# Layer-two message sweep: when ScalarE's square root table is asked for, and at which operations VectorE and GpSimd wait

## The chip, the cores and the metric

The kernel runs on one core of a Trainium2 chip. The metric is the device time of one execution in microseconds, median of the runs. TensorE (PE in the profile) multiplies matrices, VectorE (DVE) and ScalarE (ACT) work element by element, GpSimd (POOL) issues the gathers, SyncE (SP) issues the other transfers.

## The reference

A graph of 3125 nodes with 16 features and 103125 edges goes through four layers, each followed by a layer norm of the input plus the layer's output: a mean of edge attributes, a relational layer with 8 relations, a hyperbolic relational layer with 230 relations, and a layer with edge attributes. The change touches the third one, which the kernel calls "l2". Its heart:

```python
h_tan = log_map_zero(h_hyper, c)                                 # c = 0.01
msg_tan = jnp.einsum('ei,eio->eo', h_tan[src], rel_weight[etype])
msg_tan = msg_tan + rel_emb[etype]
msg = exp_map_zero(msg_tan, c)      # tanh(sqrt(c) n) * v / (sqrt(c) n), n = sqrt(max(sum(v*v), MIN_NORM))
lam = 2.0 / (1.0 - c * jnp.sum(msg * msg, axis=-1) + EPS)
wl = w * lam
numer = jax.ops.segment_sum(wl[:, None] * msg, dst, num_segments=N)
denom = jax.ops.segment_sum(wl, dst, num_segments=N) + EPS
```

So each edge's message needs a sum of squares, a square root, a tanh and a reciprocal, and then the messages are summed by their target node.

## The kernel before, in words

The edges, sorted by target, are laid out in 806 columns of 128 edges. 13 columns are a group, and there are 62 groups. The sweep goes through them in pairs of two buffer sets (s = 0, 1). The helper `pairs` writes the first two groups out, puts the following ones into a loop whose body has two groups, and writes the last two out again (for TensorE, VectorE and ScalarE). At the turn of that loop an engine runs branch and register instructions (L468).

For 8 of the 13 columns, GpSimd gathers the finished messages with an indirect DMA from a table in memory into `rows` (L687), one DMA a column. For the other 5, TensorE picks node features and relation weights with one-hot matrices that VectorE compares out of keys (`src_chunk` L1046, `rel_chunk` L1050, called between the steps of `scaled`), and VectorE multiplies and sums them.

The work for group g, engine by engine. All order is by semaphores: `then_inc` on an instruction, `wait_ge` before another.

- VectorE, in `group` (L1223): it loads the column of the group before (`group_at`, L1156), waits until the select of the group before (`s_ready`, L1227) and the scatter two groups before (`s_used`, L1229) are done, then runs `own_messages`: four times a product (L1137) and a sum (L1125) for the 5 own columns, and at the end a wait for its own four sums (`s_roww`, L1143). Then `keep` (L1090), a product for the next group; `square_sums`: the sum of squares (L1023) and the clamp (L1024); the second `keep`; two sums for the next group (L1110); `add_group` (L1150), which adds TensorE's sums of group g-1 into SBUF; and `scaled` (L1026), a chain of small steps on 128x13 values that starts with the reciprocal L1032 once tanh is there, each step waiting for the one before (`step`, L1018), with the compares for group g+2 as fillers. It ends with the multiply of the rows by their factor (L1042), which increments `s_msg`. Then the small one-hot L1008 and the select L1255, which increments `s_ready`.
- ScalarE, in `hyperbolic`: it waits for the own messages (`s_roww`) and the gathered rows, squares them (L782), waits for the clamp (`s_norm`), takes the root (L784), then tanh (L786); then `lane_hots` for group g+1: 13 activations (L749) and one over all of them (L755). The compiler puts an ACT_TABLE_LOAD before a function whose table isn't there; the trace puts it down to the function's line. Root and tanh have one each per group.
- TensorE: the relation rows of group g+1 (L1706), the node features of group g+2 (L1692, after the compares of group g+2), then the scatter of group g (L1672, after the select and the lane one-hot).
- GpSimd: before the gathers of group g it waits for the select of group g-2 (`s_ready`, g-1) and for the rows of that group to have landed.

Of the kernel before, what the change touches and what calls it, by code (L numbers as in the profile page):

```python
# [29 lines left out]
ACT = mybir.ActivationFunctionType  # L30
# [92 lines left out]
def build(nc, x, dst, src, src_flat, dst_flat, first_flat, tile_first, tile_first0, attr16, attr8, rel230, rel8, m1, root1, b1, m2,  # L123
# [15 lines left out]
    with ctx:  # L139
        def sb(name, shape, dt=F32):  # L140
            return ctx.enter_context(nc.sbuf_tensor(name, shape, dt))
# [28 lines left out]
        hot_wide = sb("hot_wide", [P, NB0])  # L170
        h_row = sb("h_row", [P, 2, ON_CHIP["l2"], F])
        part_r = sb("part_r", [P, RC])
        hot_window = sb("hot_window", [P, 2, MAX_ON, WPC])
        sq_e = sb("sq_e", [P, G, D])
        msg = sb("msg", [P, 2, G, D + 1])
# [216 lines left out]
        s_roww = sem("message_on_chip_ready")  # L392
        s_msg = sem("scaled_message_ready")
        s_sq = sem("message_squares_ready")
        s_evac = {ph: sem(f"group_sums_added_{ph}") for ph in ("l1a", "l1b", "l2")}
        s_sumread = sem("sums_read")
        s_norm = sem("squared_norms_ready")
# [262 lines left out]
        @block.gpsimd  # L660
        def _(pool):
            nc.gpsimd.iota(count[:, :], [[1, 2 * P]], base=0, channel_multiplier=0,
                           allow_small_or_imprecise_dtypes=True)
            nc.gpsimd.iota(lane[:, :], [[1, P]], base=0, channel_multiplier=0, allow_small_or_imprecise_dtypes=True)
            nc.gpsimd.iota(part[:, :], [[0, 1]], base=0, channel_multiplier=1,
                           allow_small_or_imprecise_dtypes=True)
            nc.gpsimd.iota(part_c[:, :], [[P, CHUNKS]], base=-KEY0, channel_multiplier=1,
                           allow_small_or_imprecise_dtypes=True)
            nc.gpsimd.iota(count_c[:, :], [[1, BLK8]], base=-HALF8, channel_multiplier=0,
                           allow_small_or_imprecise_dtypes=True).then_inc(s_iota, 1)  # L670
            pool.wait_ge(s_iota, 1)
            nc.gpsimd.memset(weights_big[P // 2:P, (TAB + D) // 2:], 0.0).then_inc(s_wzero, 1)
            pool.wait_ge(s_wzero, 1)
            pool.wait_ge(s_violation, 1)
            nc.gpsimd.partition_all_reduce(flag[:, 1:2], flag[:, 0:1], P, RMAX).then_inc(s_allviol, 1)

            def gather(ph, table, row=gather_row, dim=D):

                tiles = G - ON_CHIP.get(ph, 0)
                for g in range(NG):  # L680
                    s, i = g % 2, g // 2
                    if g >= 2:
                        pool.wait_ge(s_ready[ph], g - 1)
                        pool.wait_ge(s_landed[ph][s], 16 * tiles * i)
                    for k in range(tiles):
                        t = g * G + k
                        nc.gpsimd.indirect_dma_start(  # L687
                            out=rows[:, s, k, 0:dim], out_offset=None, in_=table,
                            in_offset=bass.IndirectOffsetOnAxis(ap=row[:, t:t + 1], axis=0),
                        ).then_inc(s_landed[ph][s], 16)  # L690
                pool.wait_ge(s_landed[ph][0], 16 * tiles * NG // 2)
                pool.wait_ge(s_landed[ph][1], 16 * tiles * NG // 2)

            pool.wait_ge(s_index, 1)
            pool.wait_ge(s_written, 16)
            gather("l1a", x_table)
            pool.wait_ge(s_hst, 32)
            gather("l1b", h_table, src_node, H1)


            pool.wait_ge(s_tangent, 1)

            def operand(w, s, i):
                if later(w):
                    pool.wait_ge(s_tabps, 8 * (w - 1))
                nc.gpsimd.tensor_copy(stat[:, s, :], tan_stack_T[:, bass.ds(w, 1), :].rearrange("p o e -> p (o e)")
                                      ).then_inc(s_stat, 1)
            windows(pool, operand)
            pool.wait_ge(s_index, 2)
            pool.wait_ge(s_tabst[0], 16 * (NW // 2 + 1))  # L710
            pool.wait_ge(s_tabst[1], 16 * (NW // 2))
            gather("l2", t_table)
            pool.wait_ge(s_table, 2)

            def split(q, h):
                n = (SUB[h][1] - SUB[h][0]) * D
                pool.wait_ge(s_silu, 2 * q + 2)
                nc.gpsimd.tensor_tensor(left_l3[h][:, 0:n], msg_l3[h][:, 0:n], part_l3[h][0][:, 0:n], ALU.subtract  # L718
                                        ).then_inc(s_rest, 1)
                pool.wait_ge(s_rest, q + 1)  # L720
                nc.gpsimd.tensor_copy(part_l3[h][1][:, 0:n], left_l3[h][:, 0:n]).then_inc(s_mid, 1)
                pool.wait_ge(s_mid, q + 1)
                nc.gpsimd.tensor_tensor(part_l3[h][2][:, 0:n], left_l3[h][:, 0:n], part_l3[h][1][:, 0:n], ALU.subtract
                                        ).then_inc(s_tail, 1)

            for g in range(NG):
                split(2 * g, 0)
                split(2 * g + 1, 1)
# [3 lines left out]
        def _(act):  # L732
# [42 lines left out]
            function(s_["c"][:, :], s_["b"][:, :], ACT.Sqrt, scale=C)  # L775
            function(s_["d"][:, :], s_["c"][:, :], ACT.Tanh)

            def hyperbolic(g, s, i):

                act.wait_ge(s_roww, NSW * (g + 1))  # L780
                act.wait_ge(s_landed["l2"][s], 16 * (G - ON_CHIP["l2"]) * (i + 1))
                nc.scalar.activation(sq_e[:, :, :], rows[:, s, :, 0:D], ACT.Square).then_inc(s_sq, 1)  # L782
                act.wait_ge(s_norm, g + 1)
                nc.scalar.activation(col["z"][:, :], col["ssc"][:, :], ACT.Sqrt, scale=C).then_inc(s_tanh, 1)  # L784
                act.wait_ge(s_tanh, 2 * g + 1)
                nc.scalar.activation(col["t"][:, :], col["z"][:, :], ACT.Tanh).then_inc(s_tanh, 1)  # L786

            def hyperbolic_and_lanes(g, s, i):
                hyperbolic(g, s, i)
                if has_next(g):  # L790
                    lane_hots(2, "l2", g + 1, 1 - s)
            act.wait_ge(s_sumread, 2)
            act.wait_ge(s_used["l1b"], NG)
            act.wait_ge(s_lanehot["l1b"], NG)
            lane_hots(2, "l2", 0, 0)
            pairs(act, hyperbolic_and_lanes, tail=2)
            function(s_["c"][:, :], s_["b"][:, :], ACT.Sqrt)
            function(s_["d"][:, :], s_["c"][:, :], ACT.Sqrt)
# [55 lines left out]
        def _(dve):  # L854
# [171 lines left out]
            def scaled(s, g, i):  # L1026

                v = rows[:, s, :, 0:D]
                if has_next(g, 2):
                    lanes_free("l2", g + 2, s, i + 1)  # L1030
                dve.wait_ge(s_tanh, 2 * g + 2)
                step(g, 2, V.reciprocal(col["rz"][:, :], col["z"][:, :]), lambda: src_chunk("l2", s, 0))  # L1032
                step(g, 3, V.tensor_tensor(col["u"][:, :], col["t"][:, :], col["rz"][:, :], ALU.mult), lambda: src_chunk("l2", s, 1))
                step(g, 4, V.scalar_tensor_tensor(col["a"][:, :], col["u"][:, :], -C, col["u"][:, :], ALU.mult, ALU.mult),
                     lambda: src_chunk("l2", s, 2))
                step(g, 5, V.tensor_tensor(col["a"][:, :], col["a"][:, :], col["ss"][:, :], ALU.mult), lambda: rel_chunk(s, 0))
                step(g, 6, V.tensor_scalar(col["q"][:, :], col["a"][:, :], 1.0 + EPS, None, ALU.add),
                     lambda: rel_chunk(s, 1).then_inc(s_hotT["l2"], 1))
                step(g, 7, V.reciprocal(col["q"][:, :], col["q"][:, :]), lambda: own_column("l2", g + 2, s))
                V.tensor_scalar(msg[:, s, :, D], col["q"][:, :], 2.0, None, ALU.mult)  # L1040
                step(g, 8, V.scalar_tensor_tensor(col["f"][:, :], col["q"][:, :], 2.0, col["u"][:, :], ALU.mult, ALU.mult))
                V.tensor_tensor(msg[:, s, :, 0:D], v, bc(col["f"], D), ALU.mult).then_inc(s_msg, 1)  # L1042

            def src_chunk(ph, s, c):
# [85 lines left out]
            def own_messages(g, s):  # L1130
# [9 lines left out]
                    if m:  # L1140
                        message_of(g, s, m - 1)
                message_of(g, s, NSW - 1)
                dve.wait_ge(s_roww, NSW * (g + 1))  # L1143

            def add_group(ph, g, s, off):

# [65 lines left out]
            def messages_of(ph, near_path):  # L1212
# [10 lines left out]
                def group(g, s, i):  # L1223
                    if not_first(g):
                        if near_path:
                            off = group_at(g - 1)
                        dve.wait_ge(s_ready[ph], g)  # L1227
                    if later(g):
                        dve.wait_ge(s_used[ph], g - 1)  # L1229
                    if ph == "l2":  # L1230
                        own_messages(g, s)
                    if ph == "l2":
# [7 lines left out]
                        if near_path and not_first(g):  # L1240
                            add_group(ph, g - 1, 1 - s, off)
                        scaled(s, g, i)
                        val = msg[:, s, :, :]
                    else:
                        dve.wait_ge(s_landed[ph][s], 16 * (G - on) * (i + 1))
# [841 lines left out]
```

## Time and profile before

| | us |
|---|---|
| median of 3 runs (lowest to highest) | 2996.43 (2995.28 to 2996.64) |
| profiled execution | 2994.64 |
| its span | 2992.8 |

Busy time in the span: TensorE 2566.3 us (86%), VectorE 2266.1 (76%), ScalarE 1820.1 (61%), GpSimd 1545.0 (52%). The span runs from the first to the last recorded instruction; the 1.8 us around it are start and end. A timeline row gives start, length, engine and line of one instruction or of several merged ones (x45), and in brackets the engine's idle time before it and who ended it. DVEq and ACTq are an engine's queue: register, branch and semaphore instructions, which it handles between and beside its operations.

### The profile page before, as it was taken

How to read it: one execution, taken by the hardware profiler on the slowest of the kernel's cores; microseconds unless marked ns; L12 is line 12 of the kernel's file. 1: busy time of each engine (PE TensorE's matmuls, PEld its weight loads, DVE VectorE, ACT ScalarE, POOL GpSimd, SP SyncE). 2: the span in 40 equal slices, each digit the busy share in tenths (PEclk: the TensorE clock that was granted, in tenths of full speed). 3: DMA queues.
4: the chain of work that ended last, by engine and by line, in shares of the span. 5: the costliest groups of instructions: out<-in, count | busy, mean ns of one | idle time of the engine just before them, and what ended most of it. 6: DMA issues, size and time to landing. Idle time of an engine off the chain costs nothing.

```text
span 2992.8 us, 79206 instructions
## 1 busy us (share of the span) xinstructions
PE 2566.3 (86%) x26124; PEld 2178.0 (73%) x26125; DVE 2266.1 (76%) x5453; ACT 1820.1 (61%) x3904; POOL 1545.0 (52%) x1710
## 2 busy tenths in 40 slices
PE   0759999996999999995768889898886699999995
PEld 0649999993788888885338888898885566666662
DVE  8876666664777777773558888888885699999995
ACT  0027777761455555540337777777773699999990
POOL 0017777771667777770026666666661144444440
PEclk9979999997999999997989999999997799999998
DMA  4013211111222211110871111111112122222220
GB/s 161 0 28 82 48 37 37 37 31 45 49 45 47 47 33 33 30 25 10 349 300 37 33 36 33 36 33 36 32 32 74 68 95 92 93 95 91 91 74 4
DMA packets 126910, 191.45 MB, mean 64 GB/s; under 512 B 44660, under 2 KB 103500, under 8 KB 123128
## 3 DMA queue, kind: packets, MB, share of 16 engines
q1 hardware_dynamic: 85176, 176.32, 18.2%
q0 software_dynamic: 41664, 14.30, 4.9%
q8 instruction: 31, 0.51, 0.1%
q14 instruction: 39, 0.32, 0.0%
HBM read 141.04 MB, written 49.47 MB: 64 GB/s over the span
## 4 chain that ended last, share of the span: by engine, by line
DVE 32%; PE 26%; issue 17%; POOL 9%; DMA 8%; ACT 5%; DVEq 3%; ACTq 0%; SPq 0%; POOLq 0%
PE acc L1692 14%; POOL rows L687 9%; DVE edge_keys L1563 7%; PE acc L1672 7%; DMA rows<-x_table,gather_row 4%; DVE big L1584 4%; DVE rows L1125 3%; DMA t_table<-big 3%; DVE big L1602 2%; ACT L784 2%; DVE big L1137 2%; DVE moving L1177 1%; PE acc L1874 1%; PE acc L1850 1%; DVE big L1046 1%
## 5 line engine op out<-in xcount | busy, mean ns | idle before, releaser
L1692 PE MATMUL acc<-big 128*128 128x144 bf16 (+1 forms) x10044 | 908.9, 254 | 133.4 <-DVE big L1050 95.5
L1692 PEld LDWEIGHTS acc<-big 128*128 128x128 bf16 x10044 | 796.1, 103 | 226.2 <-issue 98.9
L749 ACT ACTIVATE node_work<-count,edge_keys 128x128 bf16<-128x128 f32 x2418 | 725.6, 387 | 35.4 <-PE acc L1672 15.6
L687 POOL DMA_INDIRECT rows<-t_table,gather_row x496 | 477.1, 962 | 257.3 <-issue 130.0
L1672 PE MATMUL acc<-select,hot_lane 128*128 128x32 f32 (+2 forms) x4836 | 573.0, 277 | 22.5 <-DVE select L1255 21.9
L1672 PEld LDWEIGHTS acc<-select,hot_lane 128*128 128x128 f32 x4836 | 562.3, 194 | 29.3 <-issue 27.5
L687 POOL DMA_INDIRECT rows<-h_table,src_node x434 | 448.4, 1033 | 214.0 <-issue 120.6
L755 ACT ACTIVATE hot_lane<-node_work 128x1664 f32<-128x1664 bf16 x186 | 296.0, 1591 | 420.7 <-PE acc L1672 418.5
L687 POOL DMA_INDIRECT rows<-x_table,gather_row x372 | 358.4, 964 | 270.8 <-DMA x_table<-xc 157.8
L1672 PE MATMUL acc<-big,edge_keys 128*128 128x400 bf16 x2418 | 430.6, 333 | 21.7 <-DVE edge_keys L1563 21.6
L1090 DVE TENSOR_TENSOR big<-acc,hot_window 128x432 f32<-128x432 f32 (+2 forms) x496 | 295.4, 604 | 186.5 <-PE acc L1692 159.4
L1672 PEld LDWEIGHTS acc<-big,edge_keys 128*128 128x128 bf16 x2418 | 230.1, 98 | 187.5 <-issue 33.1
L718 POOL TENSOR_TENSOR edge_keys<-msg,edge_keys 128x112 f32<-128x112 f32 x124 | 145.9, 1176 | 393.0 <-ACT edge_keys L813 393.0
L1706 PE MATMUL acc<-big 128*128 128x136 bf16 x3720 | 253.3, 234 | 0.0
L1706 PEld LDWEIGHTS acc<-big 128*128 128x128 bf16 x3720 | 248.6, 105 | 0.0
L826 ACT ACTIVATE node_space<-count_c,src_blk 128x400 bf16<-128x400 bf16 x434 | 231.8, 614 | 3.0 <-DVE moving L1541 3.0
L1110 DVE TENSOR_REDUCE rows<-big 128x48 f32<-128x432 f32 (+1 forms) x372 | 219.2, 617 | 0.0
L1563 DVE TENSOR_TENSOR edge_keys<-edge_keys 128x896 bf16<-128x896 bf16 x372 | 213.4, 627 | 0.0
L1046 DVE TENSOR_SCALAR big<-big,part_c 128x896 bf16<-128x896 bf16 (+2 forms) x558 | 207.8, 410 | 6.2 <-DMA big<-rel_rows 6.1
L1008 DVE TENSOR_TENSOR hot_small<-count,edge_keys 128x26 f32<-128x26 f32 x248 | 45.8, 185 | 174.8 <-DMA rows<-x_table,gather_row 147.0
L834 ACT ACTIVATE big<-node_space 128x2800 bf16<-128x2800 bf16 x62 | 157.0, 2533 | 0.0
L1137 DVE TENSOR_TENSOR big<-acc,h_row 128x408 f32<-128x408 f32 x248 | 121.2, 509 | 39.3 <-DVE select L1255 26.2
(339 smaller groups left out, 3112.7 us busy)
## 6 DMA issues: line engine op xcount, KB each, us to landing
t_table<-big SPq DMA_DIRECT2D x25, 1840.0 KB, 6.5
hot_lane<-near_rows SPq DMA_DIRECT2D x62, 416.0 KB, 3.5
hot_lane<-window_rows SPq DMA_DIRECT2D x62, 416.0 KB, 3.5
big<-lane_rows SPq DMA_DIRECT2D x62, 224.0 KB
big<-lane_rows SPq DMA_DIRECT2D x62, 192.0 KB, 3.2
big<-lane_rows SPq DMA_DIRECT2D x62, 160.0 KB
big<-rel_rows SPq DMA_DIRECT2D x62, 160.0 KB
rows<-t_table,gather_row POOLq DMA_INDIRECT x496
```

The costliest lines, as they stand in the source:

```text
L687: nc.gpsimd.indirect_dma_start(out=rows[:, s, k, 0:dim], out_offset=None, in_=table, in_offset=bass.IndirectOffsetOnAxis(ap=row[:, t:t + 1 ...
L749: last = nc.scalar.activation(lane_far[:, k * P:(k + 1) * P], count[:, 0:P], ACT.Abs, scale=-1.0, bias=dst_key[:, bass.ds(g * G + k, 1)])
L755: nc.scalar.activation(hot_lane[:, s, :, :].rearrange("p k e -> p (k e)"), lane_far, ACT.Relu, bias=1.0, scale=-1.0).then_inc(s_lanehot[ph ...
L826: last = nc.scalar.activation(away[:, k * BLK8:(k + 1) * BLK8], count_c[:, :], ACT.Abs, scale=-1.0, bias=src_blk8[:, bass.ds(g * G + k, 1)])
L1046: return V.tensor_scalar(hot_T[ph][s][c], lane_row[ph][s], part_c[:, c:c + 1], None, ALU.is_equal)
L1090: V.tensor_tensor(picked(ph, s, j), gathered(ph, s, j).rearrange("p t (d w) -> p t d w", w=WPC), hot_window[:, s, k0:k1, :][:, :, None, :] ...
L1110: V.reduce_sum(to, picked(ph, s, j), AX_X).then_inc(s_row[ph], 1)
L1137: V.tensor_tensor(times_w(m, k1 - k0), selected(m).rearrange("p t (o i) -> p t o i", i=F), h_row[:, s, k0:k1, :][:, :, None, :].to_broadca ...
L1563: last = V.tensor_tensor(spread[h][i][:, 0:n * P].rearrange(by, l=LO8, d=D), hot_low[h][:, 0:n * P].rearrange(by, l=LO8, d=D), part_l3[h][ ...
L1672: return M.matmul(to, lanes, mv, start=False, stop=False, skip_group_check=True)
L1692: last = M.matmul(to[:, k - k0, :], hot_T[ph][s][c][:, k * P:(k + 1) * P], x_part[ph][i][:, c * XW[ph]:(c + 1) * XW[ph]], start=(c == 0 an ...
L1706: last = M.matmul(to[:, k - k0, :], hot_R[s][c][:, k * P:(k + 1) * P], w_sel[i][:, at0:at0 + WX], start=(c == 0 and i == 0), stop=(c == RC ...
```

## The change

A tile `warm` of one column and a semaphore `s_warm` are new. ScalarE executes one Sqrt activation on `part` into `warm` after the lane one-hot of each group (`ask_root`), for group 0 before the sweep. On VectorE three waits change place in layer two. The wait for the own sums (`s_roww`) goes from the end of `own_messages` to before the multiply L1042. The waits for the earlier select (`s_ready`) and scatter (`s_used`) go from the start of the group to behind `scaled`, in front of L1008. GpSimd's gathers of group g wait for the multiply of group g-2 (`s_msg`) and no longer for its select. The other layers keep their waits.

```diff
+        warm = sb("warm", [P, 1])
...
+        s_warm = sem("square_root_table_asked")
...
                     if g >= 2:
-                        pool.wait_ge(s_ready[ph], g - 1)
+                        pool.wait_ge(s_msg if ph == "l2" else s_ready[ph], g - 1)
...
+            def ask_root(n):
+
+                if not_first(n):
+                    act.wait_ge(s_warm, n)
+                nc.scalar.activation(warm[:, :], part[:, 0:1], ACT.Sqrt).then_inc(s_warm, 1)
+
...
                 hyperbolic(g, s, i)
                 if has_next(g):
                     lane_hots(2, "l2", g + 1, 1 - s)
+                    ask_root(g + 1)
...
             lane_hots(2, "l2", 0, 0)
+            ask_root(0)
             pairs(act, hyperbolic_and_lanes, tail=2)
...
+                dve.wait_ge(s_roww, NSW * (g + 1))
                 V.tensor_tensor(msg[:, s, :, 0:D], v, bc(col["f"], D), ALU.mult).then_inc(s_msg, 1)
...
                 message_of(g, s, NSW - 1)
-                dve.wait_ge(s_roww, NSW * (g + 1))
...
                             off = group_at(g - 1)
-                        dve.wait_ge(s_ready[ph], g)
-                    if later(g):
+                        if ph != "l2":
+                            dve.wait_ge(s_ready[ph], g)
+                    if later(g) and ph != "l2":
                         dve.wait_ge(s_used[ph], g - 1)
...
                         scaled(s, g, i)
+                        if not_first(g):
+                            dve.wait_ge(s_ready[ph], g)
+                        if later(g):
+                            dve.wait_ge(s_used[ph], g - 1)
                         val = msg[:, s, :, :]
```

## Rows read from the trace of the kernel before

**Rows 1.** One line's instructions (L782, square): count, shortest/median/longest ns, first and last start.

```profile
L782 ACT ACTIVATE sq_e<-rows x62: 375/376/379, 1568.7 to 2269.4; 128x208 f32<-128x208 f32 x62
```

**Rows 2.** Timeline of ScalarE, two groups: start, length, line, idle time before.

```profile
1879.04 0.38 ACT L782 ACTIVATE sq_e<-rows 128x208 f32<-128x208 f32 x1 [2.40 <-DVE rows L1125]
1879.44 1.28 ACT L784 ACT_TABLE_LOAD   x1
...
1880.73 0.21 ACT L784 ACTIVATE e_z<-e_ssc 128x13 f32<-128x13 f32 x1
...
1882.26 0.21 ACT L786 ACTIVATE e_t<-e_z 128x13 f32<-128x13 f32 x1
...
1891.05 0.38 ACT L782 ACTIVATE sq_e<-rows 128x208 f32<-128x208 f32 x1 [3.15 <-DVE rows L1125]
```

**Rows 3.** Timeline of VectorE, the first of these groups.

```profile
1878.24 0.77 DVE L1125 TENSOR_REDUCE rows<-big 128x16 f32<-128x272 f32 x2
...
1879.31 0.61 DVE L1090 TENSOR_TENSOR big<-acc,hot_window 128x432 f32<-128x432 f32 x1 [0.30 <-DVE rows L1125]
...
1879.84 0.36 DVE L1023 TENSOR_REDUCE e_ss<-sq_e 128x13 f32<-128x208 f32 x1
1880.23 0.17 DVE L1024 TENSOR_SCALAR e_ssc<-e_ss 128x13 f32<-128x13 f32 x1
...
1881.64 0.29 DVE L1150 TENSOR_TENSOR moving<-moving,acc 128x136 f32 x1
...
1882.60 0.24 DVE L1032 RECIPROCAL e_rz<-e_z 128x13 f32<-128x13 f32 x1 [0.67 <-ACT e_t L786]
```

**Rows 4.** Waits in the sweep (1580 to 2260 us): us in total, times, longest.

```profile
ACT sq_e L782 <- DVE rows L1125: 159.2, 60, 3.2
...
POOL rows L687 <- DVE select L1255: 97.5, 59, 1.8
...
DVE big L1137 <- DVE select L1255: 26.2, 58, 0.6
```

**Rows 5.** Chain of waits, VectorE at two group starts: start, length, what.

```profile
1874.20 0.02 DVEq L1254
...
1874.27 0.63 DVE select L1255
...
1875.19 0.07 DVE big L1137
...
1886.39 0.30 DVEq L1156
...
1886.74 0.02 DVEq L1229
...
1886.81 0.05 DVEq L1132
...
1887.10 0.07 DVE big L1137
```

**Rows 6.** One line's instructions between 1873 and 1878 us (L1156, register load).

```profile
L1156 DVEq TENSOR_LOAD <-group_off x1: 306/306/306, 1874.4 to 1874.4; - x1
```

**Rows 7.** Timeline of TensorE: its three blocks of a group, the first one twice.

```profile
1873.37 4.62 PE L1692 MATMUL acc<-big 128*128 128x144 bf16 x45 [2.18 <-DVE big L1050]
...
1877.88 3.04 PE L1672 MATMUL acc<-select,hot_lane 128*128 128x34 f32 x26
...
1880.75 3.72 PE L1706 MATMUL acc<-big 128*128 128x136 bf16 x60
...
1884.97 2.98 PE L1692 MATMUL acc<-big 128*128 128x144 bf16 x45 [0.50 <-DVE big L1050]
```

**Rows 8.** One line's instructions (L813, silu of the last layer).

```profile
L813 ACT ACTIVATE msg<-rows x124: 267/282/298, 2361.1 to 2924.5; 128x112 f32<-128x112 f32 x62, 128x96 f32<-128x96 f32 x62
...
L813 ACT ACT_TABLE_LOAD  x1: 1283/1283/1283, 2359.8 to 2359.8; - x1
```

**Rows 9.** One line's instructions in the sweep (L1046, compares).

```profile
L1046 DVE TENSOR_SCALAR big<-big,part_c x177: 303/377/591, 1583.5 to 2252.2; 128x640 bf16<-128x640 bf16 x177
```

## The prediction

> **What bounds the kernel now.** I read the page first, then the lines of the layer-two sweep, the timelines of ScalarE and VectorE for neighbouring groups, the waits ranked, and last the chain of waits at the group boundaries. The page gives no engine over 90% for the whole program, so shares decide nothing; the reader is to look in the sweep for a loop of hand-overs that closes on itself.
>
> The sweep handles 62 groups; their squares start between 1568.7 and 2269.4 us [rows 1], so one group takes 700.7 / 61 = 11.49 us. The loop is ScalarE square, VectorE sum, ScalarE root, table load, tanh, VectorE scaling and select, VectorE own messages, next square. In the group at 1879.04 [rows 2] the square ends at 1879.42, a table load runs from 1879.44 to 1880.72, and the root follows at 1880.73. VectorE had its input ready at 1880.23 + 0.17 = 1880.40 [rows 3]. So in that stretch the wait that ends last is the table load, by 0.33 us, and VectorE's result the one behind it. Then a second load (L786) between the root and tanh, tanh until 1882.26 + 0.21 = 1882.47 [rows 2], and VectorE, idle since 1881.93, goes on at 1882.60 [rows 3]. ScalarE itself has a pause: before the square at 1891.05 it is idle for 3.15 us, before the one at 1879.04 for 2.40 us [rows 2]. It sums to 159.2 us over 60 groups [rows 4]. POOL has 97.5 / 59 = 1.65 us idle per group while it waits for the select [rows 4], and its rows are needed about a group later, so its earlier start by itself buys nothing.
>
> **Part 1: the root's table asked for in the pause.** Per group a load of 1.28 us and an activation on one column are put behind the one-hot. The nearest price for the activation is the root on 13 columns, 0.21 us [rows 2]; 0.15 to 0.25 bounds it. The load has to start without the next group's data: it does, since today's L784 load starts 0.02 us after the square, 0.96 us before its input exists [rows 2, 3]. The ask takes 1.28 + 0.02 + 0.21 = 1.51 us of a pause of 2.40 or 3.15 us, so 0.8 us is left and the cost on the path is nothing; were the pause shorter than 1.51, every further tenth would go on the path. That the square may run with the root's table in place, and one-hots too, is shown only for the tanh table here; if not, more loads appear (second rival). The load itself costs the same in both places.
>
> With the load out of the way, the root waits for VectorE: product (L1090), row sum, clamp. Here the third edit joins in: the wait for own sums moves from in front of L1090 to the multiply that needs it. L1125 ends at 1878.24 + 0.77 = 1879.01 and L1090 starts at 1879.31 [rows 3]. Without the wait it follows as e_ss follows L1090, 0.08 us before the end of the previous one, at 1878.93; it ends at 1879.54 and e_ss may start at 1879.46. The square ends at 1879.42, and a hand-over between these engines takes 0.03 (L1125 to the square) to 0.13 us (tanh to L1032) [rows 2, 3]. I take 1879.48. From e_ss to the clamp's end it is 0.56 us [rows 3], so 1880.04, and the root at 1880.12 with half a hand-over. Gain 1880.73 - 1880.12 = 0.61 us. Lower end: L1090 is not earlier, the root starts at 1880.45, gain 0.28; upper end: shortest hand-overs, 0.67. VectorE's other work between (products, own rows, add to the sums) ended at 1881.64 + 0.29 = 1881.93, 0.67 us before L1032 [rows 3]; it comes about 0.36 us earlier, L1032 0.61, so 0.4 us of cover stays. Over 62 groups: 62 x 0.61 = 37.8 us.
>
> The Trainium skill ("ScalarE: Activation LUTs", What ACT_TABLE_LOAD costs) gives 1283 ns for the load and about 1380 ns more for a drain, 2.66 us for each switch. The trace agrees with the first number and not with the second: the activation stands 0.01 us after the load's end [rows 2]. The sum goes by the trace; the page's price is a rival below.
>
> **Part 2: waits for select and for the sums used, at the group's start.** The waits view puts 26.2 us over 58 groups in front of L1137 down to the select [rows 4]. The chain says that most of that is VectorE's own queue. In the groups at the loop's turn the queue runs through branch, a register load of 0.30 us at 1886.39 (L1156), an event instruction at 1886.74, and the register work of three later waits, until L1137 starts at 1887.10 [rows 5]: 0.71 us from the load, all of it after the select's dispatch and none waiting for it. Only the slot of L1229, 0.07 us, goes away. In the group inside the body the load starts at 1874.4 [rows 6], 0.13 us after the select at 1874.27; add 0.71 - 0.07 and L1137 could start at 1875.04 instead of 1875.19 [rows 5]: 0.15 us. Bounds: nothing; or the whole idle time, 26.2 us (an engine cannot gain more than it waited). I take 31 x 0.15 + 29 x 0.07 = 6.7 us, by the queue rows, which are nearer than the sum of the idle time.
>
> **Part 3: where the waits go.** One more wait stands in front of the last multiply (L1042), in a chain in which each step waits for the one before. The select, which has two waits, is preceded by an event instruction (L1254) at 1874.20, 0.07 us ahead of the select at 1874.27 [rows 5]. So the added one costs 0.08 us, between 0 (if its register work hides) and 0.2 (two instructions): -5.0 us. Its semaphore has long been reached. Behind it on VectorE stand L1008 and the select, and for the select TensorE waits. The two waits moved in front of L1008 cost nothing: they are processed while L1042 runs (0.38 us), and their semaphores belong to the select of the group before and the scatter two groups before. If that cover failed they would cost up to 0.15 us a group. POOL now waits for L1042 and not the select, 0.8 us earlier; its issue order is the same, and the rows it writes are free since L1042 was their last reader.
>
> **What is late next.** TensorE. The add of the earlier group's sums (L1150, 1881.64) needs the scatter that ends at 1877.88 + 3.04 = 1880.92 [rows 3, 7]. It comes at about 1881.2 relative to TensorE's start, so a cover of 0.2 to 0.3 us remains, and the 0.4 us before L1032 stands behind it. Nothing charged.
>
> **Sum.** 37.8 + 6.7 - 5.0 = 39.5 us. The profiled execution took 2994.64 us (span 2992.8), so 2955.1; the median of the runs stands 1.8 us above it: 2957.
>
> **Rivals.**
> - *The queue at the group's start vanishes too.* The 26.2 us of [rows 4] go entirely: 37.8 + 26.2 - 5.0 = 59 us, 2937. Against it: at the turn nothing waits for the select. Chance 0.10.
> - *The table comes back.* The saved state isn't carried round the loop, and a load stands before the root again. For all groups the gain is 6.7 - 5.0, about 2 us: 2995; for the first of each pair only, about half, 2976. Against it: silu runs 124 times in a loop of the same form with one load [rows 8]. Chance 0.07, a third of it at 2976.
> - *TensorE becomes the bound.* One of its three blocks takes 4.62 us after an idle time of 2.18 us, against 2.98 when the idle time is short. With 3.04 and 3.72 us for the other two [rows 7], less their overlap of 0.2, its cycle would be 11.2 us if every group had it: gain 0.3 x 62 = 18 us, 2978. Against it: a shorter cycle shortens the idle time. Chance 0.08.
> - *The drain of the skill's page.* As a mechanism: the ask holds ScalarE 1.38 us longer, 2.9 us in a pause of 2.4, so in half the groups the square is late by 0.5 us: 16 us of the gain lost, 2973. Nothing of it shows behind today's loads. Chance 0.03.
> - *Slower: gathers against the one-hots.* The compares of L1046 take 303 to 591 ns [rows 9]; POOL's gathers, shifted by 0.8 us, fall on them. Price 0.2 us each, five a group; from the point where more than three of five are hit, the 0.64 us gained are gone. All five: +1.0 - 0.64 = 0.4 us, 62 times 25 us: 3022. Against it: POOL already issues all through this stretch, every 1.24 us, and the median is 377. Chance 0.04.
>
> **Numbers.** Forecast 0.68, for itself 2943 to 2970 (its costs' ends: gain 0.4 to 0.85 us a group). A difference under 0.2%, 6 us, is no change here. Faster: 0.68 + 0.10 + 0.08 + 0.03 and the half-load case 0.02, with a little off for sizes: 0.91. Same: 0.05, the full-load case. Slower: 0.04. The range 2941 to 2977 leaves out the first rival's end, the full-load case and the slower one.
>
> **What would show it.** The L784 load stands under the ask's line and starts right behind L755, 62 loads of each kind remain; the root starts 1.05 to 1.1 us after the square (now 1.69); L1090 directly behind L1125; L1137 in the body 0.77 us after the select's start (now 0.92), at the turn 1.15 (now 1.22); L1042 0.1 us after L1041; ScalarE's idle time before the square still 0.8 us or more. Wrong if loads are more than 124, if L1032 waits for VectorE's own work or TensorE, or if L1046's mean rises.

## The result and the profile after

The changed kernel takes 2952.38 us (median of 4 runs, 2952.11 to 2952.80), the one before 2996.41 us (median of 4 here). The ratio is 0.9852, 95% interval 0.9839 to 0.9865: 44 us less. The forecast was 2957, its range 2941 to 2977. The profiled execution took 2952.11 us (span 2950.3), 42.5 us less than the one before.

The line of the square, as in [rows 1]: the distance from the first to the last is 656.7 us in place of 700.7, so 10.77 us a group in place of 11.49, 44 us in all. The sweep starts 2 us later than before, in stages that come before it and that the change doesn't touch.

```profile
L790 ACT ACTIVATE sq_e<-rows x62: 360/377/378, 1570.8 to 2227.5; 128x208 f32<-128x208 f32 x62
```

ScalarE's timeline after, to be laid beside [rows 2]. The reader is to see three things: no table load between square and root, a wait of 0.65 us there instead (for VectorE's clamp), and the load with its one-column activation in the pause, which still has 0.85 to 1.67 us left.

```profile
1861.85 0.38 ACT L790 ACTIVATE sq_e<-rows 128x208 f32<-128x208 f32 x1 [0.85 <-DVE rows L1136]
...
1862.87 0.21 ACT L792 ACTIVATE e_z<-e_ssc 128x13 f32<-128x13 f32 x1 [0.65 <-DVE e_ssc L1034]
...
1863.10 1.28 ACT L794 ACT_TABLE_LOAD   x1
...
1864.39 0.21 ACT L794 ACTIVATE e_t<-e_z 128x13 f32<-128x13 f32 x1
...
1870.05 1.28 ACT L784 ACT_TABLE_LOAD   x1
...
1871.34 0.20 ACT L784 ACTIVATE warm<-part 128x1 f32<-128x1 f32 x1
...
1873.22 0.38 ACT L790 ACTIVATE sq_e<-rows 128x208 f32<-128x208 f32 x1 [1.67 <-DVE rows L1136]
```

VectorE after, beside [rows 3]: the product L1101 now starts 0.09 us before its predecessor's end (1861.82), and in front of the inverse 0.35 us of waiting are left of 0.67.

```profile
1861.05 0.77 DVE L1136 TENSOR_REDUCE rows<-big 128x16 f32<-128x272 f32 x2
1861.73 0.60 DVE L1101 TENSOR_TENSOR big<-acc,hot_window 128x432 f32<-128x432 f32 x1
...
1862.26 0.37 DVE L1033 TENSOR_REDUCE e_ss<-sq_e 128x13 f32<-128x208 f32 x1
1862.66 0.17 DVE L1034 TENSOR_SCALAR e_ssc<-e_ss 128x13 f32<-128x13 f32 x1
...
1864.71 0.24 DVE L1042 RECIPROCAL e_rz<-e_z 128x13 f32<-128x13 f32 x1 [0.35 <-ACT e_t L794]
```

The waits of the sweep after (1580 to 2220 us), beside [rows 4]. ScalarE's pause has shrunk from 159.2 to 64.5 us. In front of L1148 no wait for the select is left, and still 14.6 us over 29 groups, which the view now calls "issue": VectorE's own queue at the loop's turn.

```profile
ACT sq_e L790 <- DVE rows L1136: 64.5, 60, 1.7
ACT e_z L792 <- DVE e_ssc L1034: 39.3, 60, 0.7
...
DVE e_rz L1042 <- ACT e_t L794: 19.5, 59, 0.5
DVE big L1148 <- issue: 14.6, 29, 0.6
```

The chain after at a group's start inside the body, beside [rows 5]: the multiply L1053 starts 0.03 us behind the end of L1051 (0.03 to 0.04 us before), though it has one wait more; L1148 starts 0.72 us after the select (1875.19 - 1874.27 = 0.92 before).

```profile
1878.28 0.21 DVE e_f L1051
...
1878.52 0.04 DVE msg L1053
...
1879.10 0.07 DVE select L1270
1879.17 0.03 issue
1879.20 0.31 DVEq L1166
...
1879.82 0.07 DVE big L1148
```

To see all groups and not two, I took the times between these instructions out of the timelines of each kernel (28 to 31 groups of either kind, 1590 to 2240 us). Means in us; "body" is the group inside the loop's body, "turn" the one behind the branch:

| | square to root | root to inverse | inverse to last multiply | select to L1137 | L1137 to next square | group |
|---|---|---|---|---|---|---|
| before, body | 1.69 | 1.77 | 2.43 | 0.93 | 3.85 | 11.25 |
| before, turn | 1.69 | 1.87 | 2.49 | 1.23 | 3.94 | 11.79 |
| after, body | 1.02 | 1.78 | 2.51 | 0.71 | 3.97 | 10.56 |
| after, turn | 1.04 | 1.84 | 2.47 | 1.13 | 3.94 | 11.00 |

(0.58 us from the multiply to the select is the same in all.) The root's part is 0.66 us a group, the rest of the gain under 0.15.

### The profile page after: what moved, and what is told of

Its sections match the earlier page's. It is cut to its first block, busy times and chain, and to the rows that moved or that the text cites. A ratio compares the mean times of both kernels' runs of the same rounds, so it can differ in the third digit from the quotient of the medians.

```text
span 2950.3 us, 79296 instructions
## 1 busy us (share of the span) xinstructions
PE 2534.6 (86%) x26124; PEld 2146.8 (73%) x26125; DVE 2269.5 (77%) x5453; ACT 1832.7 (62%) x3966; POOL 1531.3 (52%) x1710
## 4 chain that ended last, share of the span: by engine, by line
DVE 35%; PE 26%; issue 17%; POOL 8%; DMA 7%; DVEq 4%; ACT 2%; ACTq 0%; SPq 0%; POOLq 0%
PE acc L1707 14%; POOL rows L689 8%; DVE edge_keys L1578 7%; PE acc L1687 7%; DVE big L1599 4%; DMA rows<-x_table,gather_row 4%; DVE rows L1136 3%; DMA t_table<-big 3%; DVE big L1617 2%; DVE big L1148 2%; DVE big L1101 1%; DVE moving L1187 1%; PE acc L1889 1%; PE acc L1865 1%; DVE big L1057 1%
## 5 line engine op out<-in xcount | busy, mean ns | idle before, releaser
L1707 PE MATMUL acc<-big 128*128 128x144 bf16 (+1 forms) x10044 | 890.1, 251 | 119.8 <-DVE big L1061 83.9
L1707 PEld LDWEIGHTS acc<-big 128*128 128x128 bf16 x10044 | 776.4, 101 | 213.1 <-issue 89.3
L689 POOL DMA_INDIRECT rows<-t_table,gather_row x496 | 499.2, 1006 | 191.8 <-issue 134.3
L689 POOL DMA_INDIRECT rows<-h_table,src_node x434 | 411.6, 948 | 246.6 <-issue 115.0
L1101 DVE TENSOR_TENSOR big<-acc,hot_window 128x432 f32<-128x432 f32 (+2 forms) x496 | 295.0, 603 | 170.0 <-PE acc L1707 159.2
L1721 PE MATMUL acc<-big 128*128 128x136 bf16 x3720 | 245.2, 230 | 0.0
L1721 PEld LDWEIGHTS acc<-big 128*128 128x128 bf16 x3720 | 240.5, 103 | 0.0
L1057 DVE TENSOR_SCALAR big<-big,part_c 128x896 bf16<-128x896 bf16 (+2 forms) x558 | 212.4, 417 | 6.2 <-DMA big<-rel_rows 6.2
L1950 PE MATMUL acc<-moving,select 128*128 x1612 | 149.4, 220 | 0.0
```

Of the source, the lines that this page charges most:

```text
L689: nc.gpsimd.indirect_dma_start(out=rows[:, s, k, 0:dim], out_offset=None, in_=table, in_offset=bass.IndirectOffsetOnAxis(ap=row[:, t:t + 1 ...
L1057: return V.tensor_scalar(hot_T[ph][s][c], lane_row[ph][s], part_c[:, c:c + 1], None, ALU.is_equal)
L1101: V.tensor_tensor(picked(ph, s, j), gathered(ph, s, j).rearrange("p t (d w) -> p t d w", w=WPC), hot_window[:, s, k0:k1, :][:, :, None, :] ...
L1707: last = M.matmul(to[:, k - k0, :], hot_T[ph][s][c][:, k * P:(k + 1) * P], x_part[ph][i][:, c * XW[ph]:(c + 1) * XW[ph]], start=(c == 0 an ...
L1721: last = M.matmul(to[:, k - k0, :], hot_R[s][c][:, k * P:(k + 1) * P], w_sel[i][:, at0:at0 + WX], start=(c == 0 and i == 0), stop=(c == RC ...
```

## Experiments

Each kernel was timed in alternation with the kernel before. Its median was 2995.68 us beside ask_only, waits_only, ask_own and all_but_pool, 2997.07 beside longer_1, longer_3, start_only and inverse_early, and 2996.14 beside the other four. Line numbers in a row are those of that run's own kernel; the product L1137 of the kernel before is L1148 in the changed one, and the multiply L1042 is L1053.

### The parts alone

**ask_only** adds `ask_root` and moves no wait.

> Only the ask for the root's table is added; all waits as before. My theory (root limited by VectorE's product and sums once the load is away): the root starts when the clamp is done, 0.29 us earlier a group, 62 times 18 us: 2978. Rival (the load alone was the whole delay): 0.6 us a group, 2957. Rival (the ask costs in ScalarE's pause): 2996 or more.

2980.99 us, ratio 0.9951 (0.9934 to 0.9968): 15 us. The root starts 1.31 us (body) and 1.40 us (turn) after the square, 0.38 and 0.29 us earlier than before: the load is gone, and the wait for VectorE's clamp, behind the product L1090, took its place. Of these 0.33 us a group (20 us over all) some 7 us are lost between inverse and last multiply, 2.51 and 2.65 us against 2.43 and 2.49; why stands below.

**waits_only** is the change without the ask.

> All waits moved as in the change, no ask. My theory (table load ends last before the root, so the sums' wait buys nothing there; only the group's start gains 0.1 to 0.2 us): 0.07 to 0.15 us a group, 2987 to 2992. Rival (the waits view's 26.2 and 17.5 us are both gained): 2953 to 2970.

2995.61 us, ratio 0.9999 (0.9989 to 1.0009): nothing. The clamp is ready 0.3 us earlier, and the root still starts 1.69 us after the square in both kinds of group, at the end of the load. So the wait for the sums is worth nothing until the load is away. The small gain at the start was there (0.93 to 0.72, 1.23 to 1.13), and the compares took it back: 2.43 to 2.68 us in the body.

**ask_own** has the ask, and the wait for the own sums moved:

```diff
                 message_of(g, s, NSW - 1)
-                dve.wait_ge(s_roww, NSW * (g + 1))
...
+                dve.wait_ge(s_roww, NSW * (g + 1))
                 V.tensor_tensor(msg[:, s, :, 0:D], v, bc(col["f"], D), ALU.mult).then_inc(s_msg, 1)
```

> The ask and the wait for the own sums moved; the waits for select and sums used and GpSimd's wait as before. My theory: root 1.02 us after the square, 0.66 us a group, 41 us: 2956, and the rest of the change is worth 3 to 4 us. Rival (the waits at the group's start are worth 0.3 us or more a group): 2965 or more.

2962.41 us, ratio 0.9889 (0.9873 to 0.9906): 33 us. Square to root is 1.02 us in both kinds, the whole 0.67. The two edits need each other: the ask alone gives 15 us, the moved waits without the ask nothing, ask and own sums 33. (The wait for the own sums was not moved all by itself; in waits_only it moved with the others, and the root's start stayed.) It is 6 us slower than I expected; the turn's groups take 2.72 us from inverse to multiply.

**start_only** moves only the waits for select and sums used.

```diff
-                        dve.wait_ge(s_ready[ph], g)
-                    if later(g):
+                        if ph != "l2":
+                            dve.wait_ge(s_ready[ph], g)
+                    if later(g) and ph != "l2":
                         dve.wait_ge(s_used[ph], g - 1)
...
                         scaled(s, g, i)
+                        if not_first(g):
+                            dve.wait_ge(s_ready[ph], g)
+                        if later(g):
+                            dve.wait_ge(s_used[ph], g - 1)
```

> Only the waits for select and sums used moved behind the scaling; no ask, other waits as before. My theory: 0.08 us a group (0.21 at the start in the body, given back in part as 0.12 in the own messages): 5 us, 2991, changed by up to 6 us by how many compares meet a gather. Rival (the waits view's 26.2 us): 2970.

2996.18 us, ratio 0.9993 (0.9983 to 1.0002). Select to L1137 is 0.72 and 1.13 us, as in the change; L1137 to the next square rises from 3.85 to 3.97 in the body, and the compares cost 0.10 and 0.05 more. What is left can't be told from nothing. The 26.2 us of [rows 4] were not there to be gained, as the chain had said.

**all_but_pool** is the change with GpSimd waiting for the select as before.

```diff
-                        pool.wait_ge(s_msg if ph == "l2" else s_ready[ph], g - 1)
+                        pool.wait_ge(s_ready[ph], g - 1)
```

> The change without GpSimd's edit: its gathers wait for the select again. My theory: GpSimd isn't on the path, 2952 within 2 us. Rival (the earlier gathers slow VectorE's compares or are slowed by them, mean 377 against 361 ns): faster than the change by 3 to 6 us. Rival (GpSimd is nearly bound, 1.0 us idle a group at most): slower by 5 us or more.

2955.88 us (2953.59 to 2961.02), ratio 0.9866 (0.9849 to 0.9882), against 0.9852 for the change: the intervals overlap, so whether GpSimd's edit is worth its 3 us stays open. Its runs scatter over 7 us, those of the change over 0.7; the profiled execution is the slowest of them. In order of the edits added, the medians are 2996, 2981 (ask), 2962 (own sums), 2956 (waits at the group's start) and 2952 us (GpSimd). So on top of the ask the waits at the start come to some 6 us (ask_own and all_but_pool, whose intervals overlap a little), while alone (start_only) nothing of them shows.

### How much room the pause has

**longer_1** and **longer_3** do more work beside each ask (n = 1 and 3):

```diff
+                nc.scalar.activation(tan_part[:, 0:n, :, :].rearrange("p i w d -> p i (w d)"),
+                                     zeros[:, None, 0:NW * F].to_broadcast([P, n, NW * F]), ACT.Sqrt)
                 nc.scalar.activation(warm[:, :], part[:, 0:1], ACT.Sqrt).then_inc(s_warm, 1)
```

> The change, with one more activation of 425 columns beside each ask: about 0.45 us more in ScalarE's pause. The changed kernel's pause has 0.85 us left in the body's groups and 1.3 to 1.7 at the turn. My theory (only time beyond the pause counts): 2952 within 3 us. Rival (the ask is already at the path's edge, as with a drain behind the load): 0.45 us a group, 28 us, 2980.

> The same with 1275 columns: about 1.2 us more. My theory: late by 0.35 us in the body's 31 groups, and at the turn nothing: 11 us, 2963, less if VectorE's idle time before the inverse takes part of it. Rival (any work in the pause is free): 2952. Rival (every group pays all beyond a fixed edge): 2975 or more.

longer_1: 2952.43 us, ratio 0.9858 (0.9841 to 0.9874), the same as the change. longer_3: 2966.80 us, ratio 0.9895 (0.9878 to 0.9911), 14 us more. The ScalarE of longer_3 in a group of either kind:

```profile
1889.90 1.27 ACT L784 ACTIVATE tan_part<-zeros 128x1275 bf16<-128x1275 f32 x1
1891.08 0.19 ACT L786 ACTIVATE warm<-part 128x1 f32<-128x1 f32 x1
1891.17 0.36 ACT L792 ACTIVATE sq_e<-rows 128x208 f32<-128x208 f32 x1
...
1901.82 0.19 ACT L786 ACTIVATE warm<-part 128x1 f32<-128x1 f32 x1
1902.35 0.38 ACT L792 ACTIVATE sq_e<-rows 128x208 f32<-128x208 f32 x1 [0.34 <-DVE rows L1138]
```

In the body the square follows the ask without a gap: ScalarE is late, and L1137 to the next square is 4.21 us in place of 3.97. At the turn 0.34 us of pause remain and 3.94 us stay 3.94. That is 0.24 x 31 = 7 us; the rest is again in the compares, 2.64 for 2.47 us at the turn. So work in the pause is free up to its end, and the ask left 0.85 us of it.

### Compares against gathers

In the kernels above, the time from inverse to last multiply varied between 2.4 and 2.7 us, with nothing changed in it but one wait. In the timeline of the changed kernel two of five compares are long (0.53 and 0.58 us). The gathers that started just before them take 0.94 and 1.03 us, and the next one 1.02:

```profile
1864.31 0.94 POOL L689 DMA_INDIRECT rows<-t_table,gather_row  x1 [0.30 <-issue]
...
1864.87 0.53 DVE L1057 TENSOR_SCALAR big<-big,part_c 128x640 bf16<-128x640 bf16 x1
...
1865.40 0.37 DVE L1057 TENSOR_SCALAR big<-big,part_c 128x640 bf16<-128x640 bf16 x1
1865.56 1.03 POOL L689 DMA_INDIRECT rows<-t_table,gather_row  x1 [0.30 <-issue]
...
1866.15 0.58 DVE L1061 TENSOR_SCALAR big<-big,part_r 128x640 bf16<-128x640 bf16 x1
...
1866.73 0.37 DVE L1061 TENSOR_SCALAR big<-big,part_r 128x640 bf16<-128x640 bf16 x1
1866.89 1.02 POOL L689 DMA_INDIRECT rows<-t_table,gather_row  x1 [0.30 <-issue]
```

I sorted the compares of the sweep by their start after the last gather's start. Those over 0.45 us, of 280 to 290: 4 before, 12 after, 27 in waits_only, 29 in ask_only, 32 in ask_own, 33 in start_only, 41 in the profiled execution of all_but_pool. In the kernels before and after, all_but_pool and waits_only, every one of them starts 0.5 or 0.6 us (rounded) after a gather's start, and no compare at any other distance is long (in the other kernels a few are at 0.7 and 0.8). The reverse doesn't hold: in the kernel before 27 compares start about 0.6 us after a gather and none of them is long, in waits_only 32 of 58 aren't. So the distance is needed and doesn't suffice. Most of the long ones cost 0.13 to 0.2 us more than their 0.37. The gather beside a long compare needn't be long: it takes 0.94 us at all 4 in the kernel before, and in the changed one 0.94 at 4 and 1.01 to 1.08 at 8. The changed kernel's sweep has 114 gathers over 1.0 us, 8 of them beside a long compare; what lengthens the gathers stays open.

**few_gathers** issues 2 of 8 gathers a group and leaves out the rows of the other six:

```diff
-                tiles = G - ON_CHIP.get(ph, 0)
+                tiles = 2 if ph == "l2" else G - ON_CHIP.get(ph, 0)
...
-                act.wait_ge(s_landed["l2"][s], 16 * (G - ON_CHIP["l2"]) * (i + 1))
+                act.wait_ge(s_landed["l2"][s], 16 * 2 * (i + 1))
```

> The change, but in layer two GpSimd gathers 2 of the 8 columns of a group (the other 6 keep old rows, so the output is not the reference's). My theory: a compare takes 0.2 us longer when it starts 0.5 to 0.6 us after a gather has started; the changed kernel has 12 such compares and pays 2.5 us for them, so 2950, and no compare beyond 0.45 us where no gather runs. Rival (GpSimd or its DMAs still bound groups): 2940 or less. Rival (the long compares have another cause): they stay.

2948.0 us, ratio 0.9837 (0.9820 to 0.9853), 4 us below the change, with intervals that overlap. No compare is long: the longest of the 177 of this line takes 383 ns. Line L1057 of the changed kernel and of this one (shortest/median/longest ns):

```profile
L1057 DVE TENSOR_SCALAR big<-big,part_c x177: 304/373/592, 1584.2 to 2211.2; 128x640 bf16<-128x640 bf16 x177
```

```profile
L1057 DVE TENSOR_SCALAR big<-big,part_c x177: 304/378/383, 1584.4 to 2206.3; 128x640 bf16<-128x640 bf16 x177
```

Inverse to last multiply is 2.40 and 2.43 us, and a group in the mean 10.68 in place of 10.77 us. This ties the long compares to the gathers; it doesn't tell which part of a gather they meet.

### Who bounds the group now

**inverse_early** is the change, and VectorE's inverse of the root waits for the root and no longer for tanh:

```diff
-                dve.wait_ge(s_tanh, 2 * g + 2)
+                dve.wait_ge(s_tanh, 2 * g + 1)
                 step(g, 2, V.reciprocal(col["rz"][:, :], col["z"][:, :]), lambda: src_chunk("l2", s, 0))
+                dve.wait_ge(s_tanh, 2 * g + 2)
```

> The change, and the inverse of the root (and the first compare beside it) no longer waits for tanh but for the root only. My theory: VectorE's own work becomes the bound; its idle time before the inverse, 19.5 us over 59 groups or 0.33 us a group, is gained and no more: 20 us, 2932. Rival (the chain through ScalarE stays the bound and loses the inverse, 0.6 us a group): 2915. Rival (TensorE or GpSimd, whose wait per group is 1.1 and 0.5 us, bounds first): 2940 or more.

2931.19 us (2929.38 to 2933.17), ratio 0.9782 (0.9765 to 0.9798): 21 us below the change; no kernel with the full computation is faster here. The inverse stands ahead of the tanh's end, and of VectorE's 19.5 us of waiting for tanh 0.3 us are left, in one group:

```profile
1864.22 0.29 DVE L1161 TENSOR_TENSOR moving<-moving,acc 128x136 f32 x1
1864.42 0.23 DVE L1042 RECIPROCAL e_rz<-e_z 128x13 f32<-128x13 f32 x1
...
1864.56 0.21 ACT L794 ACTIVATE e_t<-e_z 128x13 f32<-128x13 f32 x1
1864.57 0.34 DVE L1058 TENSOR_SCALAR big<-big,part_c 128x640 bf16<-128x640 bf16 x1
...
1864.84 0.16 DVE L1044 TENSOR_TENSOR e_u<-e_t,e_rz 128x13 f32<-128x13 f32 x1
```

**inverse_only** is the same edit on the kernel before.

> The kernel before with the early inverse alone, no ask, no wait moved. My theory: tanh is followed by the product at once and the inverse and one compare leave the path, 0.37 us a group, 23 us: 2973, so that the two ideas add. Rival (VectorE had no time there): 2990 or more.

2971.04 us, ratio 0.9918 (0.9901 to 0.9934): 25 us. 25 and 44 us alone, 66 together: the ideas nearly add.

**few_inverse** is inverse_early with 2 of 8 gathers, **inverse_pool_old** is inverse_early with GpSimd waiting for the select.

> The early inverse and only 2 of 8 columns gathered. My theory: in the kernel with the early inverse GpSimd is nearly bound (squares waited 6.8 us for rows that had not landed, long compares cost 5.2 us); without both 2919. Rival (VectorE's own work is the only bound): 2931.

> The early inverse, with GpSimd waiting for the select as before the change. My theory: the gathers start 0.8 us later, and with a group of 10.4 us against 8 gathers of 1.25 us that is on the path: 0.2 to 0.4 us a group, 2945 to 2955. Rival (still off the path): 2931 within 3.

few_inverse: 2919.82 us, ratio 0.9744 (0.9727 to 0.9760), 11 us less than inverse_early. So at a group of 10.4 us the gathers have begun to cost. In the waits of inverse_early a new one is on the chain, and some squares wait for rows that haven't landed:

```profile
ACT sq_e L790 <- DMA rows<-t_table,gather_row: 6.8, 6, 1.8
```

inverse_pool_old: 2932.10 us, ratio 0.9784 (0.9767 to 0.9800): no difference from inverse_early, against my expectation of 14 to 24 us. GpSimd waits for the select in 11 groups, 6.1 us in all, and its rows land as late and as early as in inverse_early (5.3 us of waiting). Where GpSimd is the slower one it comes to the wait after the select is done, so an earlier release gives it nothing.

## Why the prediction was right, point by point

- **The root's start.** Forecast 0.61 us a group, measured 0.67 (body) and 0.65 (turn). After the ask alone it is 0.33, with the wait for the own sums moved 0.67, and without the ask the moved waits leave the root where it was. It was right that the load ends last and VectorE's clamp next. The hand-over was the shortest of my bounds: the root starts 0.21 us after the clamp's start, 0.03 to 0.04 after its end.
- **The pause takes the ask.** 62 loads of each kind, 1.28 us each, and 0.203 us for the activation; 0.85 us are left in the body, as forecast. The rival with a drain of 1.38 us behind the load would have needed all of it and 0.5 us more; longer_1 put 0.44 us more into the pause (its mean between 1580 and 2220 us went from 64.5 / 60 to 37.4 / 59 us) at no cost. The Trainium skill ("ScalarE: Activation LUTs", What ACT_TABLE_LOAD costs) gives this drain; by it the ask would have been late in the body. The trace shows the next activation 0.01 us behind the load.
- **The table is carried round the loop**, as the silu's rows had it: no load stands in front of the root in any of 62 groups.
- **The group's start.** Forecast 0.15 and 0.07 us, measured 0.22 and 0.10, but in the body 0.12 us came back between the own products: net 0.10 in each, 6 us against the 6.7 of the sum. Where they came back the trace shows as idle time behind L1136 (6.5 us over 29 groups); which queue instruction it is was not tried.
- **The added wait** in front of the last multiply is the term that was mis-sized: 0.08 us and -5.0 us forecast, 0 measured. The gap from L1051's end to L1053 is 0.03 to 0.04 us in the mean, before and after. L1254, from which I took the price, has two waits on values that both come from just before it; here the added semaphore was long reached. That explains it by form only; no run isolates it. With it at 0 the sum is 44.5 us, and 44 were measured. That this is so close is in part luck: the root gave 41 us and not 37.8, and the longer compares took some 2 us back that the sum didn't have.
- **Compares against gathers**, the slower rival, has a true mechanism and the wrong size: 0.2 us each, but only for compares that start 0.5 to 0.6 us after a gather, 12 of 290 here and not all five of each group: 2 to 3 us. In the other kernels it cost up to 8 us (41 long compares, all_but_pool), and in waits_only and start_only it took back most of the 5 us of the group's start. The sign of being wrong, "if L1046's mean rises", did come, in small: from 361 to 369 ns (186 compares of 640 columns), without the forecast being wrong.
- **TensorE as the bound** didn't come: in the waits between 1580 and 2220 us VectorE waits for TensorE in none. TensorE's slow blocks became fewer, as forecast: the node features took over 3.8 us in 14 of 59 groups before and in none after, the relation rows in 14 and 9. The granted clock in the sweep rose from 0.93 to 0.98 of the full 2.4 GHz. Windows 1580 to 2200 us of the kernel before and of the changed one, all engines' busy time, then the clock:

```profile
1580.00:2200.00 620.00, 549.50 (x7117) 541.08 (x7116) 522.40 (x1725) 472.83 (x1026) 414.71 (x431) 0.93 0.19 34
```

```profile
1580.00:2200.00 620.00, 558.00 (x7598) 549.43 (x7598) 557.87 (x1837) 513.99 (x1148) 463.30 (x461) 0.98 0.18 36
```

  VectorE is now busy for 558 of 620 us. It bounds the group next, as inverse_early shows: taking 0.33 us a group of its idle time away gave 21 us.

## What to carry to other kernels

Where an engine's table load stands in a loop of hand-overs, look for that engine's pause in the same loop, and ask for the table there; then see what was second behind the load, since without that edit only half of the gain comes. A "wait for X" in front of an instruction whose queue has just gone through a branch, a register load and wait arithmetic is the queue's time, and moving the wait gives little: the chain of waits tells the two apart. When two ideas are each worth under 0.2%, the phase between engines that share something can hide either; count the disturbed instructions before believing a sign.

## What the runs showed of the hardware

- A bf16 compare of 640 columns on VectorE takes 0.30 to 0.38 us, and in some cases up to 0.59 us. Nearly all of these start 0.5 to 0.6 us (a few: 0.7 to 0.8) after GpSimd has started an indirect DMA, though not every compare that starts there is long (27 in the kernel before are not). With the gathers thinned out (few_gathers) no compare is long. What the two share was not tried.
- An ACT_TABLE_LOAD takes 1.283 us at each of its 131 places, before and after. It starts without waiting for the semaphore of the activation behind it (in [rows 2] 0.96 us before that input exists), and in 128 of 131 places that activation starts 0.01 us behind the load.
